# Graph attention kernel: the relu of the edge scores moves from ScalarE into VectorE's dot product

### Which function is being tuned?

```python
xl = x @ Wl
xr = x @ Wr
ee = eattr @ We
xj = xl[src]
h = jax.nn.leaky_relu(xj + xr[dst] + ee, 0.2)
logits = h @ att
m = jax.ops.segment_max(logits, dst, n)
ex = jnp.exp(logits - m[dst])
denom = jax.ops.segment_sum(ex, dst, n)
out = jax.ops.segment_sum(xj * (ex / denom[dst])[:, None], dst, n)
```

### Which lines change?

ScalarE no longer applies the relu. VectorE's dot product for each of the two groups takes the maximum with zero, multiplies by `att_relu` and accumulates in one `scalar_tensor_tensor`, now directly on `zs`. Both groups run ahead of the comparison for `ST`; an addition of 128x2 behind it adds the linear column and writes `nlog`. The old operation had the linear column as the start value of its sum.

```diff
@@ ScalarE
-                    if live(k, 2, STEPS):
-                        s = (j - 2) % 2
-                        act.wait_ge(s_zs, base + k - 1)
-                        a.activation(zs[:, s, :, 0:D], zs[:, s, :, 0:D], ACT.Relu).then_inc(s_relu, 1)
@@ VectorE
-                    def weighted(u):
-
-                        s, r = (j - 2) % 2, (j - 2) % 4
-                        return v.tensor_tensor_reduce(zs[:, s, u, 0:D], zs[:, s, u, 0:D], att_relu[:, :], 1.0, zs[:, s, u, D:W],
-                                                      ALU.mult, ALU.add, nlog[:, r, u:u + 1])
-
                     if live(k, 2, STEPS):
-                        dve.wait_ge(s_relu, base + k - 1)
-                        if reused(k, 2, 4) or l:
-                            dve.wait_ge(s_lbc, base + k - 5)
-                        weighted(0)
+                        s = (j - 2) % 2
+                        dve.wait_ge(s_zs, base + k - 1)
+                        if reused(k, 2, 2) or l:
+                            dve.wait_ge(s_nlog, base + k - 2)
+                        for u in range(G):
+                            ins = v.scalar_tensor_tensor(zs[:, s, u, 0:D], zs[:, s, u, 0:D], 0.0, att_relu[:, :], ALU.max, ALU.mult,
+                                                         accum_out=ndot[:, s, u:u + 1])
+                        ins.then_inc(s_dot, 1)
...
                         v.tensor_scalar(ST[0:PB, s, :], dst_b[0:PB, s, :], node_id[0:PB, bass.ds(block_at(0), 1)], None, ALU.is_equal).then_inc(s_st, 1)
                     if live(k, 2, STEPS):
-                        weighted(1).then_inc(s_nlog, 1)
+                        s, r = (j - 2) % 2, (j - 2) % 4
+                        dve.wait_ge(s_dot, base + k - 1)
+                        if reused(k, 2, 4) or l:
+                            dve.wait_ge(s_lbc, base + k - 5)
+                        v.tensor_tensor(nlog[:, r, :], ndot[:, s, :], zs[:, s, :, D], ALU.add).then_inc(s_nlog, 1)
```

More of the change, by code:

```diff
@@ L166, in program @@
         nlog = sb("nlog", [P, 4, G])
+        ndot = sb("ndot", [P, 2, G])
         old_min = sb("old_min", [P, 4])
@@ L330, in program @@
         s_tick = sem("s_tick")
-        s_st, s_z, s_mpos, s_zs, s_relu, s_nlog, s_lbc, s_min, s_et, s_etT, s_e, s_agg, s_acc = (
-            sem(n) for n in ("s_st", "s_z", "s_mpos", "s_zs", "s_relu", "s_nlog", "s_lbc", "s_min", "s_et", "s_etT",
+        s_st, s_z, s_mpos, s_zs, s_dot, s_nlog, s_lbc, s_min, s_et, s_etT, s_e, s_agg, s_acc = (
+            sem(n) for n in ("s_st", "s_z", "s_mpos", "s_zs", "s_dot", "s_nlog", "s_lbc", "s_min", "s_et", "s_etT",
                              "s_e", "s_agg", "s_acc"))
```

### What did one profiled run look like?

How to read it: one execution, slowest core, us unless ns; L and a number is a source line. 1 busy time by engine, 2 the same in 40 slices (tenths; PEclk the granted TensorE clock), 3 DMA queues, 4 the chain that set the end, 5 groups by cost and what they waited for, 6 DMA issues and landing times.

```text
span 3816.3 us, 93462 instructions
## 1 busy us (share of the span) xinstructions
PE 3277.7 (86%) x16822; PEld 2535.6 (66%) x16823; DVE 2947.4 (77%) x9953; ACT 2614.8 (69%) x9033; POOL 1938.9 (51%) x1958
## 2 busy tenths in 40 slices
PE   3899999999999998796999999999999724599994
PEld 2688888888888886574666666666666424366662
DVE  4489999999999998785999999999999888211112
ACT  1399999999999997535999999999998513111210
POOL 1176666666666663035767677677775024311110
PEclk9999999999999999898999999999999955699997
DMA  5255555555555553007666666666665272221215
GB/s 134 71 140 133 134 133 133 132 134 134 134 134 133 133 133 78 11 0 167 151 144 148 145 145 149 145 146 147 146 146 121 54 166 79 57 89 53 81 55 145
DMA packets 306982, 449.91 MB, mean 118 GB/s; under 512 B 53204, under 2 KB 244869, under 8 KB 306922
## 3 DMA queue, kind: packets, MB, share of 16 engines
q0 software_dynamic: 94336, 246.64, 25.5%
q1 hardware_dynamic: 212586, 202.64, 22.5%
HBM read 399.01 MB, written 49.76 MB: 118 GB/s over the span
## 4 chain that ended last, share of the span: by engine, by line
PE 18%; ACT 12%; issue 11%; DVE 6%; ACTq 2%; DVEq 1%; SPq 1%; DMA 1%; POOL 1%; POOLq 0%
PE ps L1009 6%; PE ps L999 6%; ACT ETs L722 4%; PE ps L879 3%; ACT Es L710 2%; PE ps L913 2%; ACT resc L724 1%; ACT old_min L735 1%; ACT mpos L746 1%; ACT zs L704 1%; ACTq L698 1%; DVE zs L1280 1%; PE ps L889 1%; POOL tok_buf L644 1%; DVE H L1464 1%
## 5 line engine op out<-in xcount | busy, mean ns | idle before, releaser
L630 POOL DMA_INDIRECT xj<-xl_table,src_step x1760 | 1717.5, 976 | 808.0 <-PE ps L879 439.2
L879 PE MATMUL ps<-xj,Es 128*125 128x256 f32 x3520 | 944.2, 390 | 83.7 <-ACT Es L710 77.9
L913 PE MATMUL ps<-XR,ST 128*128 x3520 | 928.5, 387 | 80.3 <-issue 45.9
L1280 DVE CUSTOM_DVE_ANT_0 zs<-zs,att_relu 128x256 f32<-128x256 f32 x1760 | 846.1, 481 | 4.5 <-ACT zs L704 2.0
L879 PEld LDWEIGHTS ps<-xj,Es 128*125 128x125 f32 x3520 | 596.9, 187 | 284.0 <-ACT Es L710 112.8
L913 PEld LDWEIGHTS ps<-XR,ST 128*128 128x128 f32 x3520 | 603.3, 191 | 152.8 <-issue 105.5
L1303 DVE TENSOR_TENSOR zs<-xj,ps 128x514 f32<-128x514 f32 x880 | 603.1, 685 | 15.2 <-DMA xj<-xl_table,src_step 7.5
L704 ACT ACTIVATE zs<-zs 128x512 f32<-128x512 f32 x880 | 545.4, 620 | 90.7 <-issue 77.6
L1255 DVE SCALAR_TENSOR_TENSOR H<-H,resc,ps 125x256 f32 x880 | 421.1, 479 | 115.6 <-issue 67.7
L722 ACT ACTIVATE ETs<-mk,new_min 125x256 f32<-125x256 f32 x880 | 447.1, 508 | 41.6 <-DVE new_min L1271 33.9
L1271 DVE CUSTOM_DVE_ANT_0 mk<-mpos,ps,old_min 125x256 f32<-125x256 f32 x880 | 420.5, 478 | 48.3 <-ACT mpos L746 11.6
(11 more groups left out here) (241 smaller groups left out, 4351.5 us busy)
## 6 DMA issues: line engine op xcount, KB each, us to landing
dst_b<-dst_rows SPq DMA_DIRECT2D x880, 128.0 KB
xj<-xl_table,src_step POOLq DMA_INDIRECT x1760
XR<-in_L_ffn_w SPq DMA_DIRECT2D x16, 1024.0 KB, 7.7
ST<-ea_rows SPq DMA_DIRECT2D x880, 2.0 KB
xl_table<-XL SPq DMA_DIRECT2D x10, 1124.4 KB
tok_buf<-mpos SPq DMA_DIRECT2D x1, 7838.5 KB
XR<-tok_buf SPq DMA_DIRECT2D x8, 899.5 KB
y_tok<-mpos SPq DMA_DIRECT2D x1, 6144.0 KB
```

The lines of the kernel that those rows point to most:

```text
L630: g.indirect_dma_start(xj[:, s, u, :], None, xl_table[l], bass.IndirectOffsetOnAxis(src_step[:, u, k:k + 1], 0)).then_inc(s_xj[s], 16)
L879: mm = t.matmul(ps[0:PB, 6, 0:D], Es[:, s, u, :], xj[:, r, u, 0:D], start=u == 0, stop=u == G - 1)
L913: mm = t.matmul(ps[:, 2 * s + u, 0:W], ST[:, r, u * P:(u + 1) * P], XR[:, bass.ds(blocks[j], 1), :].rearrange("p o w -> p (o w)"), start=T ...
L1280: return v.tensor_tensor_reduce(zs[:, s, u, 0:D], zs[:, s, u, 0:D], att_relu[:, :], 1.0, zs[:, s, u, D:W], ALU.mult, ALU.add, nlog[:, r, u ...
```

### What were the times without the change?

| what | value |
|---|---|
| median of three runs | 3819.88 us |
| time of the profiled execution | 3818.44 us |
| its span in the trace | 3816.3 us |
| TensorE busy | 3277.7 us (86%) |
| VectorE busy | 2947.4 us (77%) |
| ScalarE busy | 2614.8 us (69%) |
| GpSimd busy | 1938.9 us (51%) |
| relu on ScalarE (line 704) | 880 times, 620 ns each |
| dot product on VectorE (line 1280) | 1760 times, 481 ns each |

### Did it help?

New time over old: 1.0139, so slower.

The changed kernel took 3871.55 us (median of four runs, 3867.71 to 3875.98) against 3819.95 us before (median of four runs, one more than the three in the table above). The ratio is 1.0139 with a 95% interval of 1.0126 to 1.0151: slower by 1.4%, about 52 us.

The account below looks back on a forecast made before the run. VectorE was taken to bound steady steps of the second pass, ScalarE the loop's turns, TensorE nearly the first pass. 18 us from steady steps plus 30 from turns made about 48 us less: 3772 us, range 3710 to 3850.

Parts of the forecast that it names:

- the 128x2 addition and its semaphore: In VectorE's row, each step of the edge loop: the two-column addition delays the next operation by 0.07 to 0.10 us.
- the sum: Over the edge loop: 18 us from steady steps plus 30 us from turns, about 48 us less, 3772 us.
- without the relu some time comes back at the loop's turns: At the loop's turns, one step in eight: 0.2 to 0.4 us less each over 110 turns, say 30 us.
- the dot product with constants is shorter: In steady steps on VectorE: 425 ns per dot, two save 0.11 us; net -0.04 to 0.00 us, -18 us overall.
- The other outcome that I named: Edge loop: dot no shorter (480 ns), addition costs 88 us, turns give back 30: 3878 us; chance of slower 0.24.

### Why was the prediction wrong?

The prediction said 3772 us, 48 us less than before; measured were 3871.55 us, 52 us more.

**The main cause.** The new 128x2 addition reads what VectorE's own dot product wrote, so VectorE waits for it, in the last operations of each step. VectorE's sequencer (the part that handles waits, branches and register loads, and can run ahead of the arithmetic) went on behind that wait only when the second dot product had ended. Inside the eight-step body this is harmless. In the body's last step it delays the loop's branch and the 0.6 us load of the next eight block numbers, which before ran beneath the 514-column addition (the one that makes `zs`, last in a step). The load began 0.15 us after that addition's start before the change and 0.82 us after it with the change, and the idle time behind it grew from 0.55 to 1.24 us. With that wait alone made one step older in every eighth step (the addition then reads the older dot product; all instructions are kept), the kernel took 3763.71 us, ratio 0.9869 to the kernel before instead of 1.0139: 103 us. With one wait for VectorE's own dot product of the same step added to the kernel before, in every eighth step, it took 3951.36 us, ratio 1.035. Taking the wait's effect out and adding it alone both move the time as this account says.

**How the 103 us divide.** Between the changed kernel and the one with the older wait, the distances between H updates, medians summed over the eight steps of a body, differ by 0.63 us in the first pass and 0.66 in the second, 71 us over 110 bodies. The whole passes differ by 47.0 and 58.7 us, 106 together. That leaves some 35 us, which go with TensorE's lower clock: 22 stretches inside the two passes, 75 us long together, against none with the older wait. They came with the pause and went with it.

**The step that failed: the 128x2 addition and its semaphore were priced at 0.07 to 0.10 us in every step, turns included.** That is what the addition costs while the row of operations is full: it delayed the next one by 0.07 us. What the sum left out is the turn, where its wait uncovered the branch and the load: 0.63 and 0.66 us at each of 110 turns, and the lower clock behind them, 103 us in all. I took the turn's idle time of 0.55 us as fixed. It was what remained visible of the 1.1 us from the load's start to the H update, the rest running beneath the addition, and I did not ask what in the change moves the moment at which the sequencer gets there. The diff showed it: a wait for the engine's own operation of the same step, where the old waits were for other engines or for work of a step earlier.

**The step that held: without the relu some time comes back at the loop's turns.** I had put 0.2 to 0.4 us at each turn, 30 us in all. With the relu left out of the kernel before, nothing else touched, it took 3788.73 us against 3812.53, 24 us less. The turn gave 0.22 us in the second pass; in the first it gave next to nothing, and the step behind it 0.17.

**Held in part: the dot product with constants is shorter.** I estimated 425 ns instead of 481 and 0 to 0.04 us gained in a steady step. It took 419 ns, and from start to start 0.35 us instead of 0.40 to 0.41. In the second pass a steady step went from 2.49 to 2.53 us down to 2.42 or 2.43: two dots gave 0.12 us, the addition took 0.07, and in every other step 0.05 us more came back because the first dot no longer starts 0.45 but 0.40 us behind the minimum. In the first pass a steady step stayed at 2.78 us, as I had expected where TensorE is full. Between the kernel with the relu merely left out and the one with the older wait lie 25 us, 27 of them in the second pass and -2 in the first; I had forecast 18.

**The other outcome that I named** gave 3878 us, near the measured time, but by another way: a dot product no shorter than 480 ns and 0.10 us for the addition in every step, less 30 us at the turns. That closeness is luck. The dot took 419 ns, the addition delayed its successor by 0.07 us, and the waits inside the body cost nothing: with all of them one step older the kernel took 3759.89 us, 4 us less than with the one at the turn.

With the pause taken out the kernel stood 49 us under the one before on the same chip, close to the 48 us of the sum. That too is partly luck, since the turns gave less than forecast, and the steady steps of the second pass more, those of the first nothing.

The Trainium skill, page "Perfetto Trace Analysis", section "DVE / Act Engine Instruction", describes how an instruction is pushed into a wait queue and the sequencer is then ready for the next one, which by itself would let it pass the addition that waits. The trace differs: the sequencer's next record, a register operation of line 1297 that waits for nothing, stands at 2405.44 us, 0.05 us behind the dot's end at 2405.39, the next wait at 2405.52 and the load only at 2406.47. The measurement decides. That the queue lets work pile up behind a busy engine, which the same section describes as an execution FIFO, agrees with the trace before, where the branch is recorded at 2403.84 us, ahead of the starts of the second dot (2403.89) and of the addition (2404.28).

### What carries over to other kernels?

Idle time at a loop turn is what the engine's sequencer could not hide, so ask for each edit which wait it meets last before the branch and when that clears; a wait for the engine's own operation just ahead of the turn uncovers the branch and the register loads behind it. Here such a wait cost nothing in seven steps and 0.65 us in the eighth, so measure distances between starts by their place in the unrolled body instead of as a mean. Where an engine's busy time falls and the kernel gets slower, compare the idle time marked "issue" first.

### What did the runs show that I had not expected?

- A longer pause on VectorE can cost again on TensorE: 0.5 us more at each turn brought 22 stretches at the lower clock, about 35 us in time, though no pause of TensorE itself just ahead of those in the second pass was over 0.8 us. The kernel before with one added wait had 38 such stretches in its second pass and none in its first, with VectorE's turn lengthened alike. What else is needed stays open.
- The 125x256 comparison let its successor start 0.26 to 0.27 us behind its own start in the median of each pass, before and after the change, but 0.38 us in the step of the second pass from which the prediction was worked out; about one step in nine of that pass had over 0.33 us. With the relu left out of the kernel before, the median there was 0.30 us. What sets it was not tried.
